# Moving one tile's norm to VectorE and the first slot pairs' norm to GpSimd at the seam between attention and the expert layer

### Which function is being tuned?

```python
def layernorm(x, eps=1e-5):
    m, v = jnp.mean(x, -1, keepdims=True), jnp.var(x, -1, keepdims=True)
    return (x - m) / jnp.sqrt(v + eps)

def attention(encoded, decoded, Wq, bq, Wk, bk, Wv, bv, gamma, beta):     # 16 heads of 16, S = 512, D = 256, B = 8
    q, k, v = decoded @ Wq.T + bq, encoded @ Wk.T + bk, encoded @ Wv.T + bv   # each split into heads
    z = softmax(q @ k.T) @ v
    x = z + decoded
    return layernorm(x) * gamma + beta

def ffn(x, gate_w, expert_w):                     # 8 experts, one for each row
    chosen = jnp.argmax(x @ gate_w.T, -1)
    return x + (x @ expert_w[chosen].T)           # by row

x = x + attention(ctx, layernorm(x), ...)
x = x + ffn(layernorm(x), gate_w, expert_w)
```

### What does the change do?

- Tile 29: addition and norm move from GpSimd to VectorE. GpSimd still works out the reciprocal deviation of tiles 29 and 30 (`tail_rstd`); for tile 31 ScalarE's square root stays.
- Pairs 0 and 1 (`FQ = 2`): GpSimd works out their deviations and normalises them (`first_rows`), in its program before the last residual. ScalarE normalises from pair 2 on.
- ScalarE: a small square root right behind the last exponential, then `take_zT(31)` at once; before, two square roots that wait on VectorE stood ahead of that copy. VectorE: `row_scales` is split, and `count_blocks`, the pairs' moments and `complete(1)` change places.
- TensorE: the transposes of pairs 0 and 1 stand right behind tile 29's gate, ahead of tile 30's. The register loads of a pair's expert columns (`first_columns`) stand behind the mix ahead instead of just in front of the pair's own mix's predecessor.

```diff
+    EQ, FS, FQ = ES // 2, NS - ES, 2
@@ GpSimd
-                if G >= 2:
+                if 2 <= G < GALL - 1:
                     add_z(G - 2)
-                if G >= GALL - 2:
+                if G == GALL - 2:
                     y_scale(G - 2)
                     make_x1(G - 2)
+            def tail_rstd(T):
+                i = T % 2
+                pool.wait_ge(y_var, T + 1)
+                pool.wait_ge(x1_done, T - 1)
+                nc.gpsimd.tensor_scalar(rs3[:, i, 2:3], mv3[:, i, 1:2], EPS, None, ALU.add).then_inc(y_eps, 1)
+                pool.wait_ge(y_eps, T + 1)
+                nc.gpsimd.tensor_tensor(rs3[:, i, 0:1], rs3[:, i, 2:3], neg_half[:, 0:1], ALU.pow).then_inc(y_rstd, 2)
+            def first_rows():
+                pool.wait_ge(row_var, FQ)
+                nc.gpsimd.tensor_scalar(std4[:, 0:FQ, :], mv4[:, 0:FQ, :, 1], EPS, None, ALU.add).then_inc(first_eps, 1)
+                pool.wait_ge(first_eps, 1)
+                nc.gpsimd.tensor_tensor(rs4[:, 0:FQ, 0, :], std4[:, 0:FQ, :], ..., ALU.pow).then_inc(first_rstd, 1)
+                pool.wait_ge(first_rstd, 1)
+                for q in range(FQ):
+                    for j in range(2):
+                        nc.gpsimd.tensor_scalar(xf[q][:, j, :], row_in[2 * q + j][:, 0:D], mv4[:, q, j, 0:1], rs4[:, q, 0, j:j + 1],
+                                                ALU.subtract, ALU.mult).then_inc(xf_done, 1)
+            tail_rstd(NT - 3)
+            first_rows()
             add_beta(GALL - 1)
+            tail_rstd(NT - 2)
@@ ScalarE
-            tail_std(NT - 2)
-            take_std(0, 4)
+            nc.scalar.activation(std[:, 0, 0:1], eps[:, 0:1], ACT.Sqrt)
             take_zT(GALL - 1)
             take_entry(NT - 3)
-            normalize(0)
+            copy_xfT(0)
             take_entry(NT - 2)
-            copy_xfT(0)
+            take_std(FQ, 4)
+            copy_xfT(1)
             tail_std(NT - 1)
-            normalize(1)
+            normalize(2)
             take_entry(NT - 1)
-            copy_xfT(1)
+            copy_xfT(2)
             take_entry(NT)
-            normalize(2)
+            normalize(3)
             take_entry(NT + 1)
-            copy_xfT(2)
-            normalize(3)
+            take_std(4, EQ)
             copy_xfT(3)
-            take_std(4, EQ)
...
@@ VectorE
-            row_moments(0)
-            row_moments(1)
-            for step in range(3):
-                token_major(GALL - 2, step)
-            last_z(GALL - 2)
+            turn(NT - 3)
+            last_z(NT - 3)
+            row_moments(0)
+            row_moments(1)
+            last_row(NT - 3)
+            turn(NT - 2)
+            last_z(NT - 2)
             for step in range(5):
                 choose(B - 2, step)
             row_moments(2)
+            last_row(NT - 2)
             row_moments(3)
-            last_row(NT - 2)
-            row_scales(0, 4)
-            for step in range(3):
-                token_major(GALL - 1, step)
-            last_z(GALL - 1)
+            turn(NT - 1)
             for step in range(3):
                 settle(B - 2, step)
+            last_z(NT - 1)
+            row_scales(FQ, 4)
             last_row(NT - 1)
             row_moments(4)
             complete(0)
             row_moments(5)
             for step in range(5):
                 choose(B - 1, step)
-            complete(1)
+            row_moments(6)
+            row_moments(7)
             for step in range(3):
                 settle(B - 1, step)
-            row_moments(6)
-            row_moments(7)
+            count_blocks()
             row_scales(4, EQ)
-            count_blocks()
+            complete(1)
+            place_slots()
             complete(2)
-            place_slots()
@@ TensorE
             gate_entry(NT - 3)
-            gate_entry(NT - 2)
...
-            columns = {0: first_columns(0), 1: first_columns(1)}
+            columns = first_columns(0)
             transpose_rows(0)
-            mix(0, columns[0])
+            transpose_rows(1)
+            gate_entry(NT - 2)
+            mix(0, columns)
+            columns = first_columns(1)
             gate_entry(NT - 1)
-            transpose_rows(1)
+            transpose_rows(2)
             gate_entry(NT)
-            columns[2] = first_columns(2)
-            mix(1, columns[1])
+            mix(1, columns)
+            columns = first_columns(2)
             gate_entry(NT + 1)
-            transpose_rows(2)
             transpose_rows(3)
             for q in range(2, PQ):
+                mix(q, columns)
                 if q + 1 < PQ:
-                    columns[q + 1] = first_columns(q + 1)
-                mix(q, columns[q])
+                    columns = first_columns(q + 1)
                 if q + 2 < PQ:
                     transpose_rows(q + 2)
```

More of the change, by code:

```diff
@@ L68, in xattn_ffn_kernel @@
     ES = ET - E
-    EQ, FS = ES // 2, NS - ES
+    EQ, FS, FQ = ES // 2, NS - ES, 2
     EG = TT * EB + 9
@@ L379, in xattn_ffn_kernel @@
         row_std = sem("row_std")
+        first_eps = sem("first_eps")
+        first_rstd = sem("first_rstd")
         row_rstd = sem("row_rstd")
@@ L725, in _ @@
                     make_x1(G - 3)
-                if G >= 2:
+                if 2 <= G < GALL - 1:
                     add_z(G - 2)
-                if G >= GALL - 2:
+                if G == GALL - 2:
                     y_scale(G - 2)
                     make_x1(G - 2)
+            def tail_rstd(T):
[9 more added lines that the diff above has]
+                pool.wait_ge(first_eps, 1)
+                nc.gpsimd.tensor_tensor(rs4[:, 0:FQ, 0, :], std4[:, 0:FQ, :],
+                                        neg_half[:, :].rearrange("p (a j) -> p a j", a=1).broadcast_to([P, FQ, 2]), ALU.pow).then_inc(first_rstd, 1)
+                pool.wait_ge(first_rstd, 1)
[5 more added lines that the diff above has]
+            first_rows()
             add_beta(GALL - 1)
+            tail_rstd(NT - 2)
             def store_rows(q):
@@ L891, in take_std @@
                 slots = slice(first % SR, (end - 1) % SR + 1)
-                nc.scalar.activation(std4[:, slots, :], mv4[:, slots, :, 1], ACT.Sqrt, bias=eps[:, 0:1]).then_inc(row_std, end - first)
+                nc.scalar.activation(std4[:, slots, :], mv4[:, slots, :, 1], ACT.Sqrt, bias=eps[:, 0:1]).then_inc(row_std, end - (first if first > FQ else 0))
             def normalize(q):
@@ L907, in copy_xfT @@
                 nc.scalar.activation(xfT[:, i].rearrange("p j c s -> p (j c s)"), ps[:, XFT_BANKS[i], :], ACT.Copy).then_inc(xfT_copied, 1)
-            tail_std(NT - 2)
-            take_std(0, 4)
+            nc.scalar.activation(std[:, 0, 0:1], eps[:, 0:1], ACT.Sqrt)
             take_zT(GALL - 1)
             take_entry(NT - 3)
-            normalize(0)
+            copy_xfT(0)
             take_entry(NT - 2)
-            copy_xfT(0)
+            take_std(FQ, 4)
+            copy_xfT(1)
             tail_std(NT - 1)
-            normalize(1)
+            normalize(2)
             take_entry(NT - 1)
-            copy_xfT(1)
+            copy_xfT(2)
             take_entry(NT)
-            normalize(2)
+            normalize(3)
             take_entry(NT + 1)
-            copy_xfT(2)
-            normalize(3)
+            take_std(4, EQ)
             copy_xfT(3)
-            take_std(4, EQ)
[L927 to L931, removed]
+            normalize(4)
+            for q in range(4, PQ):
                 copy_xfT(q)
@@ L934, in _ @@
                     normalize(q + 1)
-                if q + 2 < PQ:
+                if EQ <= q + 2 < PQ:
                     take_std(q + 2, q + 3)
@@ L1203, in _ @@
             y_aggr(NT - 4)
-            for step in range(3):
-                token_major(GALL - 3, step)
-            y_bn(NT - 3)
-            y_aggr(NT - 3)
             def last_z(G):
@@ L1224, in last_row @@
                 row = normed[:, T, :]
-                dve.wait_ge(y_std, T - NT + 3)
                 dve.wait_ge(x1_done, T)
-                nc.vector.reciprocal(rs3[:, i, 0:1], rs3[:, i, 2:3]).then_inc(y_inverse, 1)
+                if T < NT - 1:
+                    dve.wait_ge(y_rstd, 2 * (T + 1))
+                else:
+                    dve.wait_ge(y_std, 1)
+                    nc.vector.reciprocal(rs3[:, i, 0:1], rs3[:, i, 2:3]).then_inc(y_inverse, 1)
                 nc.vector.scalar_tensor_tensor(row, row, mv3[:, i, 0:1], gamma_bc[:, :], ALU.subtract, ALU.mult).then_inc(u_done, 1)
@@ L1230, in last_row @@
                 dve.wait_ge(x_beta, T + 1)
-                dve.wait_ge(y_inverse, T - NT + 3)
+                if T == NT - 1:
+                    dve.wait_ge(y_inverse, 1)
                 nc.vector.scalar_tensor_tensor(row, row, rs3[:, i, 0:1], x_res[T % XR], ALU.mult, ALU.add).then_inc(x1_done, 1)
@@ L1284, in row_aggr @@
                     dve.wait_ge(row_std, q - SR + 1)
-                    dve.wait_ge(row_scale, q - SR + 1)
```

(16 more changed lines are left out.)

### Where does the old version spend its time?

The page is one execution under the profiler, slowest core; times in us unless marked ns, Lnnn a source line. Parts: engine busy times, 40 slices in busy tenths (PEclk is TensorE's granted clock), DMA queues, the critical chain, the costliest instruction groups (busy, mean ns, idle before and its releaser), DMA issues.

```text
span 560.7 us, 10524 instructions
## 1 busy us (share of the span) xinstructions
PE 512.7 (91%) x2972; PEld 275.8 (49%) x2972; DVE 470.8 (84%) x854; ACT 414.2 (74%) x875; POOL 276.0 (49%) x473
## 2 busy tenths in 40 slices
PE   4899997989999999999999999999999999668881
PEld 3788885434334444444444444444444433456670
DVE  5998976967999999999999999999999965776650
ACT  5456564356889898998899898889898987356650
POOL 9213111400353455554654575576555567267763
PEclk9899999557999999999999999999999999699996
DMA  8699984622345322333332444343333123226620
GB/s 257 219 338 337 339 283 159 177 63 73 91 116 137 90 82 82 116 99 92 99 112 79 127 126 124 101 136 111 103 113 111 26 68 104 76 86 188 179 97 28
DMA packets 64503, 74.93 MB, mean 134 GB/s; under 512 B 22078, under 2 KB 39870, under 8 KB 64448
## 3 DMA queue, kind: packets, MB, share of 16 engines
q1 hardware_dynamic: 60992, 65.86, 39.1%
q0 software_dynamic: 3456, 8.41, 4.1%
HBM read 46.95 MB, written 28.33 MB: 134 GB/s over the span
## 4 chain that ended last, share of the span: by engine, by line
PE 77%; issue 6%; DVE 5%; POOL 4%; SPq 3%; DMA 2%; ACT 2%; POOLq 0%; DVEq 0%; ACTq 0%
PE ps L1520 21%; PE ps L1396 20%; PE ps L1375 14%; PE ps L1506 13%; PE ps L1427 2%; PE ps L1532 2%; PE ps L1536 2%; PE ps L1586 2%; SPq L476 1%; PE ps L1432 1%; PE ps L1444 1%; DMA work<-in_x 1%; ACT xfT L907 1%; SPq L492 1%; DVE row_max L977 1%
## 5 line engine op out<-in xcount | busy, mean ns | idle before, releaser
L977 DVE TENSOR_REDUCE row_max<-ps 128x2 f32<-128x1024 f32 x256 | 305.0, 1207 | 25.9 <-PE ps L1396 21.4
L845 ACT ACTIVATE work<-ps 128x512 f32<-128x512 f32 x512 | 274.2, 602 | 40.5 <-PE ps L1506 37.1
L1506 PE MATMUL ps<-q_op,k_op 50*128 50x512 f32 x512 | 208.3, 470 | 4.6 <-DMA q_op<-sh_scr 2.2
L1396 PE MATMUL ps<-k_op,q_op 48*128 48x512 f32 x512 | 180.5, 462 | 4.6 <-DVE row_max L977 4.0
L1396 PEld LDWEIGHTS ps<-k_op,q_op 48*128 48x128 f32 x512 | 80.0, 195 | 130.0 <-DVE row_max L977 96.4
L1520 PE MATMUL ps<-work,v_aug 128*32 128x512 f32 x1024 | 138.2, 614 | 0.8
L1506 PEld LDWEIGHTS ps<-q_op,k_op 50*128 50x128 f32 x512 | 93.7, 191 | 45.9 <-ACT work L845 27.8
L611 POOL TENSOR_TENSOR shift_parts<-maxT,shift_parts 128x32 fp32r<-128x32 f32 x32 | 8.2, 255 | 105.4 <-ACT shift_parts L776 105.4
L1375 PE MATMUL ps<-v_all,xfT 128*128 x160 | 41.3, 404 | 9.7 <-ACT xfT L907 8.3
L738 POOL DMA_INDIRECT out<-q_free,work x40 | 39.5, 987 | 16.1 <-issue 9.6
L701 POOL DMA_INDIRECT sorted_scr<-rows,work x32 | 32.8, 1025 | 19.1 <-DVE work L1131 11.5
(11 more groups left out here) (180 smaller groups left out, 711.5 us busy)
## 6 DMA issues: line engine op xcount, KB each, us to landing
op_scr<-parts SPq DMA_DIRECT2D x32, 512.0 KB, 4.0
q_op<-op_scr SPq DMA_DIRECT2D x64, 128.0 KB, 2.6
k_op<-op_scr SPq DMA_DIRECT2D x64, 128.0 KB, 2.7
k_free<-sorted_scr SPq DMA_DIRECT2D x36, 128.5 KB, 2.4
work<-in_ctxT SPq DMA_DIRECT2D x8, 512.0 KB, 5.7
work<-in_x SPq DMA_DIRECT2D x8, 512.0 KB, 6.2
q_op<-op_scr SPq DMA_DIRECT2D x64, 64.0 KB, 2.6
k_op<-op_scr SPq DMA_DIRECT2D x64, 64.0 KB, 2.7
```

The source lines that it names most:

```text
L845: nc.scalar.activation(probs[slot], st_bank("st", G, h, kt), ACT.Exp).then_inc(exp_done, 1)
L977: nc.vector.reduce_max(row_max[:, i, at:at + 2], mx_bank(G, unit), AX_X).then_inc(max_done, 1)
L1396: ins = nc.tensor.matmul(mx_bank(G, unit)[:, second, :], q_op[rows_of, pair, qt * P:(qt + 1) * P], k_op[rows_of, pair, :], start=True, sto ...
L1506: nc.tensor.matmul(bank, k_op[rows_of, pair, kt * P:(kt + 1) * P], q_op[rows_of, pair, :], start=True, stop=True).then_inc(st_ready, 1)
```

### How long did it take before?

| what | before |
|---|---|
| time, median of 3 runs | 563.66 us (562.67 to 565.68) |
| the profiled execution | 562.46 us, span 560.7 us |
| busy share of the span: PE, DVE, ACT, POOL | 91%, 84%, 74%, 49% |
| window 471 to 477 us: PE busy, granted TensorE clock | 5.82 of 6 us, 1.00 |
| window 477 to 484 us | 2.69 of 7 us, 0.73 |
| window 484 to 492 us | 6.92 of 8 us, 0.59 |
| window 492 to 502 us | 5.70 of 10 us, 1.00 |
| window 502 to 544 us: PE busy, POOL busy | 35.78 and 30.14 of 42 us, 1.00 |

### Did it help?

New time over old: 0.9877, so faster.

The changed kernel takes 556.36 us (median of 4 runs, 554.25 to 558.46) against 563.16 us before (median of 4 runs, 559.71 to 565.68, one run more than in the table of the kernel before). The ratio is 0.9877, 95% interval 0.9836 to 0.9917: faster by about 6.9 us. The profiled execution took 557.73 us, with a span of 555.9 us (before 560.7 us).

What follows compares the result with a forecast made beforehand. The prediction held no engine full at the seam, with GpSimd's stores nearly setting the end and becoming the limit afterwards; 5.2 + 1.5, about 6.7 us off 563.7, gave 557.0 us, range 553.5 to 560.8.

Steps and rivals of the forecast that it cites:

- the seam: Between attention and the expert layer: last scatter at about 491 us, 5 us earlier, first store behind it at 496; 5.2 us.
- the steady stretch: Later pairs' loop: moved register loads hide every other mix's 0.81 us wait, GpSimd becomes the limit; half of 2.6 us, 1.5 summed.
- The first mix: TensorE behind tile 29's gate: starts near 480 to 481 us instead of 486.02, and likely stays at full clock.
- the order of the tiles' gates: TensorE at the seam: no mix after tile 29's gate until 486.02 us, with tile 31's gate behind that 3.78 us mix.
- About 3.5 us: GpSimd during the last exponentials: normalising pairs 0 and 1 fits in about 3.5 us that it had spent on tile 29.
- The early copy of the last attention output: Last zT copy comes at about 477.7 us, not 480.17; behind VectorE's tile 30 work, tile 31 gains about 2.5 us.
- That tile 31 no longer stands behind a slow mix: TensorE at the seam: tile 31's gate is freed from the slow first mix, within the last scatter's 5 us gain.
- The strongest way to no gain: VectorE passes tile 29's 3 us to tile 31, or loads arrive no sooner: 562 to 564 us; within 0.5%: 0.13.

### Why was the prediction right, and where its steps missed?

Forecast were 557.0 us, range 553.5 to 560.8; measured 556.36, 6.9 us less by the ratio. The direction and the size came out. But the sum, 5.2 us at the seam between attention and the expert layer and 1.5 us in the steady stretch behind it, was not split rightly: 3.4 and 3.0 us came. That the total fits so closely is luck in part, as one term was too large by about as much as the other was too small. And one cause, the register loads, was looked for in the steady stretch alone.

**The main cause is where TensorE's register loads stand.** TensorE loads each pair's expert columns into registers. Before, these loads stood between a transpose that waits for its rows and the mix behind it, in the loop of pairs, and at the seam just ahead of the first transpose. Moved behind the mix, and ahead of the last tiles' gates, with everything else in the old order, they alone gave a ratio of 0.9898 (0.9861 to 0.9936), or 5.7 us, against 0.9877 for the whole change. The medians differ by less (4.0 us against 6.8), while the traces agree with the ratios: counted from the end of the last attention matmul the last store came 5.6 us sooner with the loads moved alone, and 6.4 us sooner with the whole change. Put back in the loop of the changed kernel the loads cost 2.4 us. The loads have no rows of their own in the trace; what shows them is the idle time in front of the next matmul (1.92 us "issue" ahead of the first transpose at 484.14 us), and that it goes when they alone are moved. The Trainium skill, "Perfetto Trace Analysis", section Sequencer Loop, has each engine's sequencer push an engine instruction into the engine's queue, and start a control instruction itself, in microcode. Taken that a register load is such a control instruction, which no run here shows, matmuls behind a load can't be queued until it is done, and the idle times here agree.

**The steady stretch: the mechanism was right, the size too small.** The prediction held that every other mix waits about 0.8 us for register loads behind a late transpose, that GpSimd's stores then become the limit, and counted half of 2.6 us. All of it came: the 38 stores behind those of the first pair took 48.7 us instead of 51.7, 3.0 us less, and with the loads moved in the loop alone of the old kernel 48.8 us, at a ratio of 0.9932. The prediction gave TensorE 2.59 us for a pair, as much as GpSimd's two stores take; with the loads out of the way a pair needed 2.32 us, so that GpSimd set the pace throughout.

**The seam: 5.2 us were forecast, and 3.4 us came** (the first store behind the last scatter started 20.51 us after the end of the last attention matmul instead of 23.95; a single profile is uncertain by some 1.6 us here). Its steps:

- The first mix: forecast near 480 to 481 us, at full clock. It started 3.73 us after attention's end, where 480 to 481 would be 2.6 to 3.6 in the trace before, and took 1.97 us instead of 3.78. Near enough; but the low clock was not escaped. It came later: the granted clock was 0.79 from 484 to 492 us and 0.84 from 492 to 502, and two of the next three mixes took 2.95 and 3.34 us.
- Why the first mix was late before was read wrongly. The prediction saw the order of the tiles' gates; 1.7 us of it were the register loads of pairs 0 and 1. Moving them, in the seam and in the loop, with all else as before let the last scatter start 2.5 us sooner, counted from the first normalise.
- "About 3.5 us" for GpSimd on pairs 0 and 1 was mis-sized: it took 6.8 us, 5.12 of them in the four normalising instructions. The add-and-multiply of the same size that GpSimd ran on the other tiles takes 0.56 us; these subtract and multiply, and took 1.28 us each. Behind them stood tile 30's deviation, which the change had moved from ScalarE to GpSimd, and VectorE waited 2.45 us for it. So tile 31's row was ready 1.0 us earlier, not 2.5 (8.72 us after attention's end, before 9.74).
- The early copy of the last attention output was worth nothing in the change as made: it was done 0.67 us after attention's end, and VectorE took it up after 3.89 us, before after 3.73. The 1.0 us by which the row came earlier was gained after that step, where VectorE had waited 1.42 us for ScalarE's square root before. With the GpSimd instructions at half their time it was used 0.18 us after the copy, and the kernel took 554.59 us.
- That tile 31 no longer stands behind a slow mix on TensorE was right, and was the larger part of the seam's gain: TensorE took the tile up 0.06 us after its row was written, before 2.43 us after. It is the end of the first mix that counts, and not the place of tile 31's steps alone: with the tile's transposes moved ahead of the first mix in the old kernel, beside the loads in the loop, the kernel took 562.45 us, 2.2 us more than without that edit. The mix then waited for tile 31's row, and both VectorE's finish of the first pair (a wait of 4.06 us) and the gating of tile 31 waited for the mix.

**The strongest way to no gain** was that VectorE passes tile 29's work on as a delay. Part of it is real, but by another way: the wait for GpSimd. That normalising on GpSimd, as the change writes it, had no measurable worth is shown by the kernel in which ScalarE does it instead: 557.35 us, ratio 0.9881. With GpSimd adding a negated mean it is worth more: 554.59 us, ratio 0.9834.

The rest, about 1 us of the whole change beyond the register loads (0.8 us by the traces), is not clear of the noise. How it is split between tile 29 on VectorE, the order of the tables and the clock was not tried, and remains open.

### What carries over to other kernels?

Look at what stands between a late wait and the next matmul in TensorE's program: two register loads there kept every other mix waiting 0.7 to 0.8 us, and four delayed the first mix by 1.7 us at a seam; behind the eight matmuls of a mix they cost nothing that the trace shows. When a chain is to be shortened by reordering, follow it through every in-order queue that it passes: here both TensorE's gating of the last tile and VectorE's finish of the first pair stood behind the first mix, and an edit that made that mix later, to bring one step ahead of it, lost time. Before moving work to a slower engine, take its duration from the same instruction with the same operations, and see what stands behind it in that engine's program.

### What did the runs show of the hardware?

- GpSimd's two-operation instruction on 128x256 float32 with two per-row scalars took 1.24 us (median) as subtract and multiply, and 0.64 us as add and multiply, on the same rows and in the same place; only the mean was read negated and from another small tile, and whether that counts was not tried apart. The Trainium skill, "GPSIMD Engine Reference", section 3.1 (Elementwise), has about 2.6 cycles for each element with two input tensors and about 1.8 in the best case, which for 256 elements in each row at the 1.2 GHz of its example makes an estimate of 0.38 to 0.56 us. The add form comes near it, the subtract form takes twice as long or more, and the measurement decides.
- GpSimd's power of -0.5 on four elements in each row took 1.21 us (1.03 us in the kernel that adds), on one element 0.56 us.
- The level of TensorE's clock moved rather than went. Before, TensorE did nothing from 478.34 us on, the granted clock fell from 1.00 to 0.50 (1.2 GHz) at about 480.2, and the first mix ran at 0.50 for 3.78 us. In the changed kernel the first mix ran at 1.00 (2.4 GHz), and the fall came at about 488.7, 0.8 us behind the end of 3.08 us in which TensorE did nothing. The Trainium skill, "TensorE: Matmul & The Clock Gate", section What's actually happening, names the same two levels and puts them down to how busy the engine has been.
